# Reordering the tail of a two-layer graph-attention kernel, with nine products on TensorE ahead of its last group

### What is the reference?

```python
h = relu(layernorm(x))                                   # layer 0
e = (tanh(h @ W + b) @ a)[:, 0]
w = where(adj > 0, exp(e - max), 0)                      # by row
x = x + (w / sum(w)) @ (h @ W)
h = relu(layernorm(x))                                   # layer 1
u = (h @ W1.T + b1) @ Ww[0] + bw[0];  v = (h @ W2.T) @ Ww[0]
att = softmax(where(adj > 0, u[:, None] + v[None, :], -9e15), axis=1)
prop = att @ h                                           # rows without neighbours: h
x = x + 0.5 * prop + 0.5 * h
```

### What does the change do?

The bounds move from ahead of group 1's rows to behind group 0's rows, with a wait for `calm`, which GpSimd writes. Group 1's rows move ahead of VectorE's copy of tile 4; the collecting of tile 3 moves behind group 1's weights and that of tile 4 behind group 2's rows. On ScalarE the first copy of tile 6 moves ahead of group 2's mask scalings and cast. TensorE gets nine bf16 products of 512 columns, on the bank of the turned first halves, between the last two layer-1 groups; nothing reads them. The eight f32 products at the start of the kernel stay.

```diff
+CLOCK_LAST = 9
@@ ScalarE
             make_exp1(2)
+            copy_half(SPLIT, 0)
             scale_masks(2, (0,))
             make_hi1(2)
             scale_masks(2, (1,))
-            copy_half(SPLIT, 0)
             copy_half(SPLIT, 1)
@@ look_at_bounds
+                dve.wait_ge(negc_ready, 2)
                 mark(dve.tensor_scalar(risk[:, 2:3], calm[:], 0.5, None, ALU.is_lt))
@@ VectorE
             add_rows(0)
+            look_at_bounds()
             collect_slots(0)
...
             own_shift()
             collect_slots(2)
+            add_rows(1)
             copy_half(4, 0)
-            look_at_bounds()
-            add_rows(1)
-            collect_slots(3)
             score(1)
             weigh1(1)
             own_ratio()
-            collect_slots(4)
+            collect_slots(3)
             copy_half(5, 0)
             add_rows(2)
+            collect_slots(4)
             score(2)
@@ TensorE
-            def keep_clock(bank, n):
+            def keep_clock(bank, n, unit):
                 for _ in range(n):
-                    pe.matmul(acc[:, bank, :].rearrange("p (t d) -> p t d", t=GT), ident[:],
-                              ident[:].rearrange("p (o d) -> p o d", o=1).to_broadcast([P, GT, P]), start=True,
+                    pe.matmul(acc[:, bank, :].rearrange("p (t d) -> p t d", t=GT), unit[:],
+                              unit[:].rearrange("p (o d) -> p o d", o=1).to_broadcast([P, GT, P]), start=True,
                               stop=True)
...
             layer1(LAST - 1)
+            keep_clock(0, CLOCK_LAST, ident_b)
             general_on = is_general(pe)
             layer1(LAST).then_inc(layer1_summed, 1)
```

More of the change, by code:

```diff
@@ L1234, in make_list @@
                 mm.then_inc(list_done, 1)
-            def keep_clock(bank, n):
+            def keep_clock(bank, n, unit):
                 for _ in range(n):
-                    pe.matmul(acc[:, bank, :].rearrange("p (t d) -> p t d", t=GT), ident[:],
-                              ident[:].rearrange("p (o d) -> p o d", o=1).to_broadcast([P, GT, P]), start=True,
+                    pe.matmul(acc[:, bank, :].rearrange("p (t d) -> p t d", t=GT), unit[:],
+                              unit[:].rearrange("p (o d) -> p o d", o=1).to_broadcast([P, GT, P]), start=True,
                               stop=True)
             pe.wait_ge(ident_ready, 1)
-            keep_clock(OWN_BANK, CLOCK_UP)
+            keep_clock(OWN_BANK, CLOCK_UP, ident)
             transposes(0)
```

### What does the profiler show before the change?

The page is one execution under the profiler, slowest core; times in us unless marked ns, Lnnn a source line. Parts: engine busy times, 40 slices in busy tenths (PEclk is TensorE's granted clock), DMA queues, the critical chain, the costliest instruction groups (busy, mean ns, idle before and its releaser), DMA issues.

```text
span 113.4 us, 2163 instructions; the slowest of 8 cores (106.6 to 113.4 us)
## 1 busy us (share of the span) xinstructions
PE 85.9 (76%) x693; PEld 66.5 (59%) x693; DVE 80.4 (71%) x398; ACT 55.0 (48%) x146; POOL 40.9 (36%) x68
## 2 busy tenths in 40 slices
PE   4999773898896689857779995599997399796030
PEld 2444451676684458646669983378995387684020
DVE  2485389999999974968798591830797984976750
ACT  5041785669894779462263440845301808172300
POOL 6087709603303281000578885076002222022100
PEclk9999999679999769999999999769999769999755
DMA  3998499999999869999999999999999400000003
GB/s 52 224 246 282 75 81 57 79 81 87 97 78 88 81 39 79 75 72 84 75 77 77 84 77 146 164 99 130 181 169 139 100 26 0 0 0 0 0 12 104
DMA packets 3856, 10.25 MB, mean 90 GB/s; under 512 B 604, under 2 KB 1372, under 8 KB 3712
## 3 DMA queue, kind: packets, MB, share of 16 engines
q0 software_dynamic: 2432, 7.37, 66.2%
q1 hardware_dynamic: 1408, 2.69, 8.9%
HBM read 27.79 MB, written 0.26 MB: 247 GB/s over the span
## 4 chain that ended last, share of the span: by engine, by line
DVE 37%; PE 30%; ACT 13%; issue 10%; another core or an unknown queue 4%; POOL 1%; POOLq 1%; ACTq 0%; DVEq 0%
PE acc L1292 11%; PE acc L1238 9%; PE acc L1200 5%; DVE junk L736 5%; DVE stats L695 4%; DVE fg L752 4%; ACT arena L572 3%; PE acc L1276 3%; DVE flagmax L764 2%; DVE gmat L758 2%; ACT arena L567 2%; ACT arena L621 2%; DVE meanvar L698 2%; ACT arena L549 2%
## 5 line engine op out<-in xcount | busy, mean ns | idle before, releaser
L1292 PE MATMUL acc<-gmat,arena 128*128 128x258 f16 x224 | 29.2, 286 | 2.5 <-ACT arena L572 2.5
L1292 PEld LDWEIGHTS acc<-gmat,arena 128*128 128x128 fp8e4 x224 | 22.2, 102 | 6.9 <-DVE sums L869 1.2
L1200 PE MATMUL acc<-gmat,arena 128*128 128x259 f16 x128 | 18.0, 301 | 3.3 <-issue 3.3
L572 ACT ACTIVATE arena<-acc 128x1024 uint16<-128x1024 uint16 x11 | 11.1, 1020 | 18.1 <-PE acc L1276 13.3
L1200 PEld LDWEIGHTS acc<-gmat,arena 128*128 128x128 fp8e4 x128 | 13.4, 107 | 6.9 <-issue 4.0
L567 ACT ACTIVATE arena<-rows,nbias,rstd 128x128 f32<-128x128 f32 x32 | 13.1, 480 | 4.9 <-DVE nbias L709 4.9
L405 POOL TENSOR_TENSOR rstd<-veps,minus_half 128x4 f32<-128x4 f32 x8 | 8.2, 1022 | 19.5 <-DVE veps L700 19.5
L1189 PE MATMUL acc<-wl,arena 128*128 128x128 f32 x64 | 9.6, 295 | 4.2 <-ACT arena L535 4.2
L1189 PEld LDWEIGHTS acc<-wl,arena 128*128 128x128 f32 x64 | 8.0, 196 | 7.2 <-ACT arena L535 7.2
L1311 PE MATMUL acc<-gmat,arena 128*128 128x129 f16 x88 | 7.1, 245 | 6.6 <-DVE gmat L944 3.6
L736 DVE CUSTOM_DVE_ANT_0 junk<-arena,wl 128x128 f32<-128x128 f32 x32 | 7.8, 289 | 5.5 <-ACT arena L549 3.2
(11 more groups left out here) (165 smaller groups left out, 148.3 us busy)
## 6 DMA issues: line engine op xcount, KB each, us to landing
arena<-in_adj_own_t POOLq DMA_DIRECT2D x3, 512.0 KB, 16.4
rows<-in_x SPq DMA_DIRECT2D x1, 1024.0 KB, 9.9
rows<-in_x SPq DMA_DIRECT2D x2, 256.0 KB, 4.3
rows<-in_x SPq DMA_DIRECT2D x1, 512.0 KB, 7.9
arena<-in_adj_own_t POOLq DMA_DIRECT2D x2, 256.0 KB, 9.2
out<-outb SPq DMA_DIRECT2D x2, 128.0 KB, 2.4
wl<-in_w0ab SPq DMA_DIRECT2D x1, 193.0 KB, 3.6
wl<-in_w1all SPq DMA_DIRECT2D x1, 129.5 KB, 9.8
```

Source lines behind the costliest of these rows:

```text
L572: act.activation(turned_words[:, s, h, :], pTurnWords[h], ACT.Copy, scale=8.0).then_inc(copied[h], 1)
L1200: mm = pe.matmul(acc[:, OWN_BANK + t, 0:2 * E1 + 1], mask_own[:, jb, t * P:(t + 1) * P], gmat0[:, jb, 0:2 * E1 + 1], start=(jb == 0), stop ...
L1292: mm = pe.matmul(acc[:, bank, 0:2 * E1], turned_f8[:, s, k, :, parity], gmat0[:, jb, 0:2 * E1], start=(jb == 0), stop=(jb == JB - 1))
```

### What were the times without the change?

| | |
|---|---|
| median of 3 runs | 116.41 us (115.7 to 118.07) |
| the profiled execution | 115.71 us |
| its slowest core, core 5 | span 113.4 us, granted TensorE clock 0.908 |
| cores 0, 3 | 107.4, 106.6 us |
| core 2 | 111.9 us |
| busy on core 5 | PE 76%, DVE 71%, ACT 48%, POOL 36% |

### Faster or slower?

Faster: a run takes 3.1% less time than it did.

The change is faster. In the session of the forecast the median was 114.19 us (112.62 to 115.23, 4 runs), with the kernel before at 117.24 us (115.7 to 118.51, 4 runs); the ratio is 0.969, 95% interval 0.962 to 0.975. It was timed again later, on another chip beside other kernels: 111.57 us (110.22 to 112.53, 7 runs) against 116.33 us, ratio 0.954 (0.946 to 0.961). A ratio leaves disturbed executions out and so isn't the quotient of the medians.

The account below looks back on a forecast made before the run. TensorE was taken as bound by late gathers and one chain through VectorE, ScalarE and GpSimd. Gains of 3.4 us (core 5) and 3.1 us (core 2), some lost to gathers: 116.4 - 3.2 = 113.2 us, 8 in 10 between 111.4 and 115.2.

Parts of the forecast that it names:

- The sum: Gains added per core: core 5 0.9 + 2 + 0.5 = 3.4 us, core 2 2.6 + 0.5 = 3.1 us.
- Tile 6's first copy is worth 0.9 to 2.6 us: Copy ahead of two mask scalings and a cast: 0.9 us (core 5) to 2.6 us (core 2) off the path.
- all that follows shifts: Behind tile 6's first copy, the last sums, last rows and last group were to move earlier with it.
- About 2 us net for group 1: Core 5's wait ahead of layer-1 group 1: up to 2.65 us and 0.8 us of slow clock go, 2 us net.
- The bounds delay only work that has slack: Bounds moved before the first slot tile fill VectorE idle time of 1.54 us and delay only work with slack.
- The nine products take 2.2 us and give 0.5 us: Ahead of the last group, 2.2 us inside a 3.6 us gap; that group takes 0.55 us, not 1.03.
- The strongest way to slower: VectorE waits in group 1's rows, tile 4's copy stalls TensorE, products run at half speed (4.4 us): about 117.5 us.

### Why was the prediction right, and where its terms were off?

**The main cause.** Before, TensorE waited 0.93 to 2.91 us on every core for ScalarE's first copy of tile 6, which stood behind two mask scalings and a cast, and these behind VectorE's late rows of group 2. The change removes that wait on all 8 cores, and the time from collecting tile 5 to the last layer-1 group falls from 13.58 us to 11.20 us on the mean of the cores. With everything but the moves of the bounds, group 1 and tile 3's collecting, the kernel had a ratio of 0.967 to the kernel before on one chip and of 0.980 on another. So the end of this wait and the products give 2.0 to 3.3% together, and the products' share is 0.4 us. The earlier rows of group 1 give 1.3% more (0.954 with them, on the chip of the 0.967).

**Forecast and range.** The forecast of 113.2 us lies 1 us under the measured 114.19 us, which came with a slower 117.24 us for the kernel before in that session; 116.41 us times the ratio 0.969 is 112.8 us. Direction and range held. The sum held better than its terms, and that was in part luck: as the next paragraphs show, some terms were too large and the clock was left out.

**"Tile 6's first copy is worth 0.9 to 2.6 us, since all that follows shifts with it."** The wait was read rightly, but "all that follows shifts" failed. On core 2 the wait was 2.60 us, and the time from VectorE's collecting of tile 5 to the last group fell from 12.99 to 11.22 us: 1.8 us, not 2.6. The two ends, first before and then after the change:

```profile
93.80 0.42 DVE L869 TENSOR_REDUCE sums<-acc 128x129 f32<-128x258 f32 x1
106.79 1.03 PE L1311 MATMUL acc<-gmat,arena 128*128 128x129 f16 x8 [3.60 <-DVE gmat L944]
```

```profile
92.19 0.43 DVE L871 TENSOR_REDUCE sums<-acc 128x129 f32<-128x258 f32 x1 [1.28 <-PE acc L1294]
103.41 0.63 PE L1313 MATMUL acc<-gmat,arena 128*128 128x129 f16 x8 [0.92 <-DVE gmat L946]
```

The collecting starts behind tile 5's sum, which the copy doesn't move, and from there VectorE's chain needs 11.2 us to the last group (the near constant over the cores). On TensorE the 2.60 us went, its wait ahead of group 3 grew from 0.36 to 1.74 us, and its gap ahead of the last group shrank from 3.60 to 2.86 us, products included: 2.0 us net. Of this 0.2 us lies ahead of tile 5's collecting, which VectorE reached late before (its row has no bracket) and now waits for. On core 5, the slowest before and the one the sum was made for, 0.9 us was forecast; there the same time was 11.69 us already, so at most 0.5 us could come of it. In the other direction, the forecast left out the clock in this place: on cores 0, 3, 4 and 7 of the kernel before, the sum behind the wait ran partly at 1.2 GHz (granted clock 0.55 from 90 to 92 us on core 0), 2.8 to 3.6 us in place of 1.94, and there 14.3 to 14.6 us fell to 11.2.

**The copy's gain was put down to ScalarE's move alone.** That was half the story. With ScalarE's move alone the wait fell to 0 to 0.71 us; with everything but that move it fell to 0 to 1.33 us and the ratio was still 0.967. VectorE's new order gives group 2's exponent early, and does it only with both its moves. With tile 4's collecting moved alone in the kernel before, waits of 2.4 us stayed on four cores, the slowest among them; with group 1 early, tile 4's collecting left in place and ScalarE's order as before, waits of 1.6 to 2.9 us stayed on all 8. The forecast didn't name this second way. Its sum didn't need it, as both ways remove one wait and not two: from collecting tile 5 to the last group it took 11.3 us with ScalarE's move alone, 11.4 with everything but that move, and 11.2 with all (means of the cores).

**"About 2 us net for group 1 on the core that waited 2.65 us."** Right on size for such a core, as far as one execution of each shows. The change and the kernel without the moves of the bounds, group 1 and tile 3's collecting ran on one chip. Without them cores 5 and 6 were the slowest, with waits of 2.84 and 2.24 us ahead of group 1 and spans of 110.4 and 110.2 us; with them neither waited there and the spans were 108.1 and 108.4 us. The medians of the time were 113.62 and 111.57 us. On the mean of the cores group 1's moves give less, 0.8 us, since group 0 starts 0.74 us later.

**"The bounds delay only work that has slack."** Shown: with the bounds moved behind tile 3's collecting instead, group 0 started at 78.33 us, where it is 78.19 us in the change, and the kernel took 112.01 us against 111.57 us, with ratios whose intervals overlap.

**"The nine products take 2.2 us and give 0.5 us."** They took 2.10 us, in a gap that is 2.86 us without them and not the 3.6 us of before, and the last group went from 1.03 to 0.62 us: 0.4 us. The granted clock in that stretch was 1.00 with them and 0.50 without, where TensorE had been idle for 2.86 us. The Trainium skill, "TensorE: Matmul & The Clock Gate", Part 1, says that the throttled state is the default and activity releases it; the two traces agree, 1.00 where TensorE was kept busy and 0.50 behind the idle time. Its section "Wait — 56ns, not 53.3ns?" has a spacing of 215.7 ns from start to start for 512 columns at full clock, which would make nine products 1.94 us, an estimate. The trace agrees on the spacing; core 1 after the change, duration (lowest, median, highest) in ns, then first and last start:

```profile
L1240 PE MATMUL acc<-ident_b x9: 377/379/379, 103.4 to 105.2; 128*128 128x512 bf16 x9
```

The 2.10 us run to the end of the last product, which takes 0.38 us; the 1.72 us up to its start are 215 ns a product.

**"The strongest way to slower: VectorE blocked in group 1's rows for a late slot, and the copy of tile 4 late."** The first half happened, the cost didn't. Core 1 after the change (line 890 adds the gathered rows, 866 is the copy):

```profile
77.68 0.35 DVE L890 SCALAR_TENSOR_TENSOR x<-sums,rden,arena 128x128 f32<-128x128 f32 x1 [1.48 <-DMA arena<-in_xm,offsets]
79.16 0.35 DVE L890 SCALAR_TENSOR_TENSOR x<-sums,rden,arena 128x128 f32<-128x128 f32 x1 [1.13 <-DMA arena<-in_xm,offsets]
79.32 2.03 PE L1313 MATMUL acc<-gmat,arena 128*128 128x129 f16 x32
80.43 0.68 DVE L866 TENSOR_SCALAR arena<-acc 128x512 int32<-128x512 int32 x1
81.26 1.93 PE L1294 MATMUL acc<-gmat,arena 128*128 128x258 f16 x16
```

VectorE waited 2.6 us for two slots and gave the copy at 80.43, but TensorE was in group 0's 2 us of products until then, and its next sum has no wait. Only core 4 paid, 0.81 us.

**Left open.** With ScalarE's move alone the median fell by 1.8%, or by 0.8% over the few executions that a ratio would count. With that move, tile 4's later collecting and the products the ratio was 0.980 on one chip and 0.967 on another, 2.0 and 3.3%. The products are 0.3 to 0.4% of that; whether tile 4's collecting adds anything once ScalarE has moved isn't shown. Nor is it shown why group 0 starts 0.7 us later with group 1's moves, and why the first session gave 3.1% and the later one 4.6%.

### What carries over to other kernels?

When a wait on an in-order engine ends with work that several engines hand on, look for every queue in which its last step stands behind other work: here ScalarE's reordering, or VectorE's two moves together, removed the same wait, and what they take off the path doesn't add. Then ask which chain takes over: follow the engine that starts from an event the change doesn't move (here VectorE from tile 5's collecting) and take the gain only down to that chain's length. With eight cores and a metric of the slowest, price each wait on the cores that come last: collecting tile 4 later, alone, lowered the mean time from group 1 to the last group by 1.2 us (19.2 to 17.95) and left the kernel's time where it was (116.30 us against 116.22), since the cores that came last kept their 2.4 us.

### What did the runs show of the hardware?

After the same idle time the clock differed between cores. In the kernel before all 8 cores were idle 3.60 us ahead of the last group; on six the group then took 1.02 or 1.03 us, on cores 0 and 4 it took 0.62 us. Windows of core 0 and of core 1, each with its last group (us, busy of PE, PEld, DVE, ACT, POOL, then granted clock, DMA share, GB/s):

```profile
102.00:103.00 1.00, 0.38 (x7) 0.41 (x8) 0.45 (x2) 0.06 (x1) 0.00 (x0) 1.00 0.03 8
```

```profile
103.00:104.00 1.00, 0.00 (x0) 0.00 (x0) 0.66 (x5) 0.59 (x2) 0.00 (x0) 0.83 0.00 0
104.00:105.00 1.00, 0.10 (x2) 0.13 (x3) 0.69 (x3) 0.34 (x1) 0.00 (x0) 0.50 0.00 0
105.00:106.00 1.00, 0.92 (x8) 0.66 (x7) 0.04 (x1) 0.00 (x0) 0.00 (x0) 0.50 0.10 25
```

The length of the last gap alone doesn't tell either: in the changed kernel without its nine products TensorE was idle for 2.86 us there, and the last group took 1.02 or 1.03 us on all 8 cores. It was the same with the waits ahead of tile 6's sum in the kernel before: behind 2.91, 2.37, 2.27 and 2.00 us the sum ran partly at half the clock, behind 2.67, 2.60 and 2.26 us it did not.

On some cores TensorE also stalled near 66 to 72 us with the bracket "issue", one or a few products at a time and some 0.73 us between their starts, while ScalarE and VectorE waited for a source that the profile calls remote. Core 5 of the kernel before:

```profile
69.80 0.22 PE L1276 MATMUL acc<-ident_b,arena 128*128 128x128 bf16 x1 [0.53 <-issue]
70.53 0.22 PE L1276 MATMUL acc<-ident_b,arena 128*128 128x128 bf16 x1 [0.51 <-issue]
71.27 0.33 PE L1276 MATMUL acc<-ident_b,arena 128*128 128x128 bf16 x3 [0.53 <-issue]
```

It stands in the traces of kernels with and without each part of the change, on three or four cores of most (after the change on cores 0, 1 and 3), and its cause is open.
